# Attention scores on two row tiles of 64 rows with four masked key copies, and values by 4 products a group

**Profiler page.** One profiled execution on the slowest core, in us unless ns is written; L12 is line 12 of the kernel. 1 busy time (PEld: TensorE's weight loads), 2 busy tenths in 40 slices (PEclk: granted clock), 3 DMA queues, 4 the chain that ended last, 5 costly groups with the idle time before them and its releaser, 6 DMA issues. The chain is left out here.

```text
span 1250.8 us, 26334 instructions
## 1 busy us (share of the span) xinstructions
PE 1027.7 (82%) x10017; PEld 736.9 (59%) x10017; DVE 719.0 (57%) x2205; ACT 509.8 (41%) x784; POOL 506.3 (40%) x566
## 2 busy tenths in 40 slices
PE   6715888675878848999992679989999989989998
PEld 1103666543555525666661567878888778856665
DVE  7662788875666654877773544444444546335554
ACT  2434777442333324666662223332233435222222
POOL 4200466666665651555556643444333441001110
PEclk9957999867787878999996555565555779669999
DMA  8324444151111122333321100111110211013331
GB/s 262 143 61 151 146 145 139 45 187 47 39 45 40 44 73 84 119 127 119 124 97 59 35 26 27 30 31 33 32 31 27 86 40 30 18 35 103 94 88 41
DMA packets 67628, 97.13 MB, mean 78 GB/s; under 512 B 18768, under 2 KB 40336, under 8 KB 66736
## 3 DMA queue, kind: packets, MB, share of 16 engines
q1 hardware_dynamic: 55376, 77.74, 19.9%
q0 software_dynamic: 8192, 16.79, 4.4%
q10 hardware_dynamic: 3936, 0.92, 0.4%
HBM read 64.75 MB, written 30.67 MB: 76 GB/s over the span
## 5 line engine op out<-in xcount | busy, mean ns | idle before, releaser
L1742 DVE TENSOR_REDUCE split_table<-attn_psN 128x16 f32<-128x1024 f32 x62 | 75.9, 1223 | 155.2 <-PE attn_psN L1539 151.2
L1539 PE MATMUL attn_psN<-attn_keys,attn_queries 32*128 32x128 f32 x992 | 136.0, 406 | 23.2 <-DMA early_ctxT<-in_ctxT 10.7
L1684 ACT ACTIVATE split_table<-attn_psT 128x2048 f32<-128x2048 f32 x32 | 60.1, 1877 | 196.9 <-PE attn_psT L1560 196.9
L1539 PEld LDWEIGHTS attn_psN<-attn_keys,attn_queries 32*128 32x128 f32 x992 | 105.8, 281 | 56.9 <-issue 35.8
L1006 POOL TENSOR_TENSOR moe_h_lo<-moe_hid,moe_h_hi 128x512 f16<-128x512 f32 x78 | 90.6, 1161 | 105.6 <-ACT moe_h_hi L1161 100.6
L1573 PEld LDWEIGHTS attn_psO<-heads_vheads,split_table 128*64 128x64 f32 x2048 | 100.3, 200 | 13.4 <-issue 8.8
L1573 PE MATMUL attn_psO<-heads_vheads,split_table 128*64 128x18 f32 x2048 | 107.1, 257 | 0.0
L1258 DVE SCALAR_TENSOR_TENSOR moe_hid<-moe_psU,split_to_hidden,moe_act_g 128x512 f32<-128x512 f32 x110 | 81.1, 748 | 41.2 <-ACT moe_act_g L1155 41.0
L1155 ACT ACTIVATE moe_act_g<-moe_psG,split_unscale 128x512 f32<-128x512 f32 x110 | 75.6, 687 | 59.1 <-PE moe_psU L1090 43.9
L1556 PE MATMUL attn_psT<-attn_queries,attn_keys 32*128 32x128 f32 x1024 | 90.3, 433 | 4.3 <-DVE attn_shift L1758 3.6
L1556 PEld LDWEIGHTS attn_psT<-attn_queries,attn_keys 32*128 32x128 f32 x1024 | 78.1, 291 | 9.1 <-DVE attn_shift L1758 7.0
(11 more groups left out here) (263 smaller groups left out, 2592.7 us busy)
## 6 DMA issues: line engine op xcount, KB each, us to landing
mlstm_vals<-in_values SPq DMA_DIRECT2D x16, 544.0 KB, 3.4
mlstm_keys<-in_keys SPq DMA_DIRECT2D x16, 512.0 KB, 3.4
scratch_ys<-cell_h SPq DMA_DIRECT2D x26, 256.0 KB, 2.0
res_x<-in_x SPq DMA_DIRECT2D x16, 256.0 KB, 6.3
early_ctxT<-in_ctxT SPq DMA_DIRECT2D x16, 256.0 KB, 6.3
scratch_x<-split_table SPq DMA_DIRECT2D x16, 256.0 KB, 2.3
ffn_x<-scratch_x SPq DMA_DIRECT2D x32, 128.0 KB, 2.9
out<-raw_keys SPq DMA_DIRECT2D x32, 128.0 KB, 2.3
```

What stands on the lines that cost most here:

```text
L1539: ins = pe.matmul(bank[:, at:at + P], queries[g % 3][rows, b, :, :].rearrange("p n t -> p (n t)"), keys[g % 3][rows, b, :, :].rearrange("p ...
L1684: act.activation(probT[half][:, :, :, :].rearrange("p r b q -> p (r b q)"), psT[:, :], ACT.Exp).then_inc(prob_done, 1)
L1742: v.tensor_reduce(peak[:, :, 2 * i:2 * i + 2, :], plain_bank(g, i).rearrange("p (r b m t) -> p r b m t", r=HR, b=2, m=HM), AX.X, ALU.max). ...
```

**Starting point.**

| what | value |
|---|---|
| median of 3 runs | 1262.59 us (1262.53 to 1263.86) |
| profiled execution, its own time | 1252.59 us |
| span of the profile | 1250.8 us |
| TensorE matmul (PE) busy | 1027.7 us (82%) |
| TensorE weight load (PEld) busy | 736.9 us (59%) |
| VectorE (DVE) busy | 719.0 us (57%) |
| ScalarE (ACT) busy | 509.8 us (41%) |
| GpSimd (POOL) busy | 506.3 us (40%) |
| mean granted clock of TensorE | 0.784 |

**Computes.**

```python
q = _split_heads(query @ Wq.T + bq)
k = _split_heads(key @ Wk.T + bk)
v = _split_heads(value @ Wv.T + bv)
score = jnp.einsum('bhqd,bhkd->bhqk', q, k) * SCALE
attn = jax.nn.softmax(score, axis=-1)
out = jnp.einsum('bhqk,bhkd->bhqd', attn, v)
out = out.transpose(0, 2, 1, 3).reshape(query.shape[0], query.shape[1], D)
return out @ Wp.T + bp
```

**Change tried.** The attention uses row tiles of 64 partitions (`HR` 2 instead of 4), each with eight heads, told apart by two query copies and four key copies. `plain` is one call of four products with 256 columns in place of two halves of four products with 128. `scores` goes by quarters of a group instead of halves, over two pairs of key copies, so its bank `psT` has two banks instead of four. The freed banks give `values` two buffers (`psO`) and the heads' projection a bank of its own (`psB`). The order of the work on TensorE, ScalarE and VectorE is rewritten to quarters. In the routing the values of a group come from 4 products of 128 rows by 128 columns instead of 16 of 64 by 64; four transfers a group, issued by ScalarE, then move them to their partitions, and the context lies one group further to make room. Some buffers are laid over others (identity, third set of feed-forward weights, two of the inputs there).

```diff
             def project_k(g):
                 pe.wait_ge(v_raw, ONE + g)
-                pe.matmul(psKV[:, :], given.wk[:, :], given.ctxT[:, g * GROUP:(g + 1) * GROUP], start=True, stop=True).then_inc(k_full, 1)
+                pe.matmul(psKV[:, :], given.wk[:, :], given.ctxT[:, (g + 1) * GROUP:(g + 2) * GROUP], start=True, stop=True).then_inc(k_full, 1)
 
             def project_v(g):
                 pe.wait_ge(k_raw, ONE + g + 1)
-                for b in range(GB):
-                    at = (g * GB + b) * S
-                    for half in range(2):
-                        ins = pe.matmul(psKV[half * S:(half + 1) * S, b * S:(b + 1) * S], given.ctxT[:, at:at + S],
-                                        given.wv[:, half * S:(half + 1) * S], start=True, stop=True)
+                for t in range(TILES):
+                    at = (g + 1) * GROUP + t * P
+                    ins = pe.matmul(psKV[:, t * P:(t + 1) * P], given.ctxT[:, at:at + P], given.wv[:, :], start=True, stop=True)
...
+                staged, final = (given.ctxT[:, n * GROUP:(n + 1) * GROUP].rearrange("p (t n c) -> p t n c", t=TILES, n=2) for n in (g + 1, g))
                 act.wait_ge(v_full, ONE + g + 1)
-                act.activation(given.ctxT[:, g * GROUP:(g + 1) * GROUP], psKV[:, :], ACT.Copy).then_inc(v_raw, 1)
+                act.activation(given.ctxT[:, (g + 1) * GROUP:(g + 2) * GROUP], psKV[:, :], ACT.Copy).then_inc(v_raw, 1)
+                act.wait_ge(v_raw, ONE + g + 1)
+                act.wait_ge(v_moved, ONE + 16 * 4 * g)
+                for b2 in range(2):
+                    for half in range(2):
+                        act.dma_start(final[half * S:(half + 1) * S, :, b2, :], staged[b2 * S:(b2 + 1) * S, :, half, :]).then_inc(v_moved, 16)
...
-    HN, HM, HR = 2, 2, 4
+    HN, HM, HR = 2, 4, 2
     RH = D // HR
-    HALF = TILES // 2
...
+        psN, psT = r.ps("psN", [P, HR * 512]), r.ps("psT", [P, HR * 512])
+        psO = [r.ps(f"psO{c}", [P, 512]) for c in range(2)]
+        psF, psB = r.ps("psF", [P, 512]), r.ps("psB", [P, 512])
...
-            def plain(g, i, rh):
-                if rh:
-                    pe.wait_ge(half_plain, ONE + 4 * g + i + 1)
-                else:
-                    pe.wait_ge(q_done, ONE + g + 1)
-                    pe.wait_ge(k_done, ONE + g + 1)
-                    pe.wait_ge(peak_done, ONE + (4 * g + i if g else max(i - 1, 0)))
+            def plain(g, i):
+                pe.wait_ge(q_done, ONE + g + 1)
+                pe.wait_ge(k_done, ONE + g + 1)
+                pe.wait_ge(peak_done, ONE + (4 * g + i if g else max(i - 1, 0)))
+                if g and i == 0:
+                    pe.wait_ge(shift_done, ONE + g)
                 bank = plain_bank(g, i)
                 for b2 in range(2):
                     b = 2 * i + b2
-                    for half in range(2):
-                        rr = 2 * half + rh
+                    for rr in range(HR):
                         rows = slice(rr * RH, (rr + 1) * RH)
-                        at = half * 512 + (rh * 2 + b2) * P
-                        ins = pe.matmul(bank[:, at:at + P], queries[g % 3][rows, b, :, :].rearrange("p n t -> p (n t)"),
+                        ins = pe.matmul(bank[:, rr * 512 + b2 * HM * S:rr * 512 + (b2 + 1) * HM * S],
+                                        queries[g % 3][rows, b, :, :].rearrange("p n t -> p (n t)"),
                                         keys[g % 3][rows, b, :, :].rearrange("p m t -> p (m t)"), start=True, stop=True)
-                ins.then_inc(plain_done if rh else half_plain, 1)
+                ins.then_inc(plain_done, 1)
 
             def turn_peak(g):
                 pe.wait_ge(parts_done, ONE + g + 1)
-                pe.wait_ge(prob_done, ONE + 2 * g)
-                pe.matmul(psT[:, 0:P], parts[:, :, :, :, :].rearrange("p r w b m -> p (r w b m)"), identb[:, :],
+                pe.matmul(psN[:, 0:P], parts[:, :, :, :, :].rearrange("p r w b m -> p (r w b m)"), identb[:, :],
                           start=True, stop=True).then_inc(turned, 1)
 
-            def scores(g, half):
+            def scores(g, i):
                 pe.wait_ge(shift_done, ONE + g + 1)
-                pe.wait_ge(prob_done, ONE + 2 * g + half)
-                for bl in range(2 * HALF):
-                    b = 2 * HALF * half + bl
-                    for rr in range(HR):
-                        rows, at = slice(rr * RH, (rr + 1) * RH), rr * 512 + bl * P
-                        pe.matmul(psT[:, at:at + P], keys[g % 3][rows, b, :, :].rearrange("p m t -> p (m t)"),
-                                  queries[g % 3][rows, b, :, :].rearrange("p n t -> p (n t)"), start=True, stop=False)
-                    for rr in range(HR):
-                        rows, at = slice(rr * RH, (rr + 1) * RH), rr * 512 + bl * P
-                        ins = pe.matmul(psT[:, at:at + P], sel[rows, b, :], shift[rows, :], start=False, stop=True)
+                pe.wait_ge(prob_done, ONE + 4 * g + i)
+                for b2 in range(2):
+                    b = 2 * i + b2
+                    for mp in range(HM // 2):
+                        for rr in range(HR):
+                            rows = slice(rr * RH, (rr + 1) * RH)
+                            at = rr * 512 + (b2 * HM // 2 + mp) * P
+                            pe.matmul(psT[:, at:at + P], keys[g % 3][rows, b, 2 * mp:2 * mp + 2, :].rearrange("p m t -> p (m t)"),
+                                      queries[g % 3][rows, b, :, :].rearrange("p n t -> p (n t)"), start=True, stop=False)
+                        for rr in range(HR):
+                            rows = slice(rr * RH, (rr + 1) * RH)
+                            at = rr * 512 + (b2 * HM // 2 + mp) * P
+                            ins = pe.matmul(psT[:, at:at + P], sel[rows, b, mp, :], shift[rows, :], start=False, stop=True)
                 ins.then_inc(scores_done, 1)
 
             def values(g, i):
-                half, il = i // HALF, i % HALF
-                n_ = 2 * g + half
+                n_ = 4 * g + i
                 pe.wait_ge(prob_done, ONE + n_ + 1)
                 pe.wait_ge(v_done, ONE + g + 1)
-                pe.wait_ge(heads_done, ONE + n_)
+                if n_ >= 2:
+                    pe.wait_ge(heads_done, ONE + n_ - 1)
                 for at in range(HP1):
-                    rr, n = at // HN, at % HN
+                    rr, n, mp = at // 4, at // 2 % 2, at % 2
                     for b2 in range(2):
-                        col = (il * HP1 + at) * 2 * VW1
-                        ins = pe.matmul(psO[b2 * S:(b2 + 1) * S, col:col + 2 * VW1], probT[half][:, rr, 2 * il + b2, n * S:(n + 1) * S],
+                        ins = pe.matmul(psO[i % 2][b2 * S:(b2 + 1) * S, at * 2 * VW1:(at + 1) * 2 * VW1],
...
             def turn_heads(g):
-                pe.wait_ge(heads_done, ONE + 2 * g + 2)
-                if there(g + 3):
-                    pe.wait_ge(q_done, ONE + g + 4)
-                elif g:
+                pe.wait_ge(heads_done, ONE + 4 * g + 4)
+                pe.wait_ge(const_step, ONE + 8)
+                if g:
                     pe.wait_ge(out_done, ONE + g)
                 for t in range(TILES):
-                    ins = pe.transpose(psF[:, t * P:(t + 1) * P], heads[:, t, :], ident[:, :])
+                    ins = pe.transpose(psB[:, t * P:(t + 1) * P], heads[:, t, :], ident[:, :])
                 ins.then_inc(h_turned, 1)
 
             def project(g):
                 pe.wait_ge(headsT_done, ONE + g + 1)
                 for t in range(TILES):
-                    ins = pe.matmul(psF[:, t * D:(t + 1) * D], headsT[:, t * P:(t + 1) * P], wp[:, :], start=True, stop=True)
+                    ins = pe.matmul(psB[:, t * D:(t + 1) * D], headsT[:, t * P:(t + 1) * P], wp[:, :], start=True, stop=True)
                 ins.then_inc(projected, 1)
 
-            pe.matmul(psF[:, 0:D], bvs[:, :], wp[:, :], start=True, stop=True).then_inc(const_step, 1)
+            pe.matmul(psB[:, 0:D], bvs[:, :], wp[:, :], start=True, stop=True).then_inc(const_step, 1)
             turn(0)
             q_(0)
-            for first in (0, 2):
-                for rh in range(2):
-                    plain(0, first, rh)
-                    plain(0, first + 1, rh)
+            for i in range(TILES):
+                plain(0, i)
             turn(1)
             q_(1)
             turn_peak(0)
+            pe.wait_ge(sel_in, ONE + 16)
             for g in range(LAST):
                 now, one, two, was = there(g), there(g + 1), there(g + 2), there(g - 1)
                 if one:
-                    plain(g + 1, 0, 0)
+                    plain(g + 1, 0)
                 if now:
                     scores(g, 0)
                 if one:
-                    plain(g + 1, 0, 1)
+                    plain(g + 1, 1)
+                if now:
+                    scores(g, 1)
+                    values(g, 0)
+                if was:
+                    turn_heads(g - 1)
```

(155 more changed lines are left out.)

63 lines of the change are left out of this document (29 added, 34 removed).

**Outcome.** The kernel now needs 5.4% less time.

The kernel after the change takes 1197.4 us (median of 4 runs, 1196.68 to 1197.98) against 1263.22 us of the kernel before (4 runs beside it): a ratio of 0.946, 95% interval 0.9411 to 0.951.

A forecast was written before the change was run, and what follows sets the result against it. The prediction took TensorE, mostly at 1.2 GHz, to bound the attention. Minus 56 us there (3.5 us a group over 16 groups) and about 7 us less from the routing's value projection led to 1200 us, range 1150 to 1290.

The forecast's parts named there:

- TensorE and its clock bound the attention: Attention: TensorE busy 380.38 of 435.00 us at mean clock 0.59; a group takes 27.64 us slow, 15.48 us fast.
- The change adds 5.1 us a group at 1.2 GHz, 2.6 us at 2.4 GHz: Attention: score product rounds go from eight to sixteen a group, unmasked products unchanged; a group costs 32.7 or 18.1 us.
- About 85% of the groups at full clock, the rest slow throughout, half a microsecond of new waits: Attention: fuller array brings the clock back; a group averages 20.7 us, 3.5 us less.
- forecast mix: Attention: 0.85 of groups at 18.6 us, new waits included, and 0.15 at 32.7 us, averaging 20.7 us.
- The forecast of 56 us less for the attention: Attention: 3.5 us less a group over 16 groups, minus 56 us.
- Fewer value products in the routing are worth 7 us: Routing: value products go from 16 to 4 a group, perhaps half of 33.8 us busy goes, about 7 us reaches the end.
- The strongest other way, the clock staying down in every group: Attention: 8.5 us more a group over 16 groups, about 1390 us; a slower kernel was given 0.27.
- The total: Whole kernel: 1200 us, range 1150 to 1290; faster 0.68, same 0.05, slower 0.27.

**Why the prediction was right or wrong.**

The main cause of the outcome is TensorE's clock in the attention. There the granted clock (0.5 is 1.2 GHz, 1 is 2.4 GHz) rose from 0.61 to 0.86 on average, and fifteen groups took 327.2 instead of 375.8 us, although TensorE had more rounds of score products to do. It is the tile shape that did it: with row tiles of 64 rows in the old order and with the old PSUM banks the attention's clock was 0.91 and the kernel took 1188.33 us; with the new order and banks but row tiles of 32 rows, two at a time, so that the score products had the same rounds and columns and half of the rows were idle, the clock was 0.58 and the kernel took 1327.35 us.

- *TensorE and its clock bound the attention.* Right. The slow groups before the change had TensorE busy for 27.55 of 27.70 us at a clock of 0.50, so hardly any wait was there to remove, as this window of one such group shows (busy PE, PEld, DVE, ACT, POOL, clock, DMA share, GB/s):

```profile
930.50:958.20 27.70, 27.55 (x311) 22.96 (x309) 11.93 (x32) 9.13 (x10) 10.32 (x11) 0.50 0.11 30
```

  The Trainium skill ("TensorE: Matmul & The Clock Gate", section "Why this matters for your kernels") advises keeping TensorE busy without a break to get full throughput. By this trace that is not sufficient, as those groups stayed at 1.2 GHz. The same page of the Trainium skill says in its section "Part 3: Packing small matmuls — row/col tiling" that most of the array sits idle where a product uses fewer than 128 rows or columns. No run here measures the idle part of the array; what the run with 64 of 128 rows filled shows beside it is a lower clock, 0.58 against 0.86.
- *The change adds 5.1 us a group at 1.2 GHz, 2.6 us at 2.4 GHz.* Wrong in size. The score rounds did double, but the unmasked products, which the prediction left unchanged, became cheaper: as one call of four products with 256 columns they are 4.54 us busy in a group at full clock, 5.67 us before. A whole group at full clock went from 15.48 to 17.07 us, plus 1.6 us and not 2.6, and the 1.1 us of the unmasked products are about the difference. The price at 1.2 GHz was not met by a run: no group of the kernel after stayed there throughout.
- *About 85% of the groups at full clock, the rest slow throughout, half a microsecond of new waits.* Right in direction, wrong in form. Thirteen of the fifteen groups are at 1.2 GHz for a part of their time and come back in the same group; they last 21.28 to 24.58 us, and only the last two are at full clock throughout. A mean clock of 0.86 is 28% of the time at 1.2 GHz, against 24% in the forecast mix (0.15 x 32.7 of 20.7 us). The waits were mis-sized too: TensorE was idle for 1.74 us of the 22.27 us of a middle group, against 0.15 us in a slow group before. By an estimate, 17.07 us at full clock, half of the 6.9 us at 1.2 GHz and 1.6 us more of waits give 22.1 us for that group. In the mean a group took 21.8 us, 20.7 forecast; before the change 25.05 us, 24.2 assumed. The forecast of 56 us less for the attention stands beside 56.4 us measured from the first turned maximum to the last stage (48.6 us in the fifteen groups, 7.8 us behind them), in part because these errors cancel.
- *Fewer value products in the routing are worth 7 us.* Wrong in sign: the routing ended 4.8 us later. Their busy time on TensorE fell by only 7.2 us in all, the last copy of values came no earlier for it (481.47 us with 4 products and with 16), and the four transfers after the last values held ScalarE in front of the work that opens the second part. With the 16 products put back and no transfers the routing ended at 661.0 instead of 665.7 us, and the kernel took 1192.27 us. The step that failed is that it counted the products taken away and gave the transfers no cost.
- *The strongest other way, the clock staying down in every group.* It did not come. How real it was is seen from the kernel with half-filled rows, whose clock stayed at 0.58 and which took 1327.35 us; its groups of 29.8 us were shorter than the 32.7 us forecast for slow ones, but it is another kernel, with narrower unmasked products.
- *The total.* 1200 us forecast, 1197.4 us measured, and so close in part by luck. The routing lost 4.8 us where 7 us of gain were forecast, the start of the attention gained 3.7 us that no step named, and 10.4 us of the measured 65.8 lie in no trace, since the profiled execution of the kernel before, from which the prediction was worked out, was 10.6 us quicker than its median of 1263.22 us.

What stays open: why the clock falls in thirteen of the fifteen groups. The trace shows value products on both sides of the turned maximum and two waits, 0.40 and 0.65 us, ahead of the fall; with the old order and the same tile shape the mean clock was higher. No run changed these alone. Nor does a run separate the filled rows from the width of the unmasked products, which were 256 columns in both kernels with a high clock and 128 in the one with half-filled rows.

**What to carry to other kernels.**

Where TensorE is busy all the time and the granted clock still reads 0.5, look at the shape of the products, and count the rows that they fill side by side: here a shape with twice the rounds of score products and all 128 rows filled was faster than one with fewer rounds and unmasked products that fill half of the rows (1197.4 against 1263.22 us). Price a group at both clocks and take the share of each from the profile, since the clock can move more time than the products do. And give every transfer that a compute engine issues a cost of its own in that engine's queue, above all where it stands in front of the first work of the next part.

**What the runs showed of the hardware that was not expected.**

- Added work can be free: two more query products in each group, 2.1 to 4.2 us of TensorE, left the time of the kernel before at a ratio of 1.0039 (0.9986 to 1.0093), as the mean clock of the attention rose from 0.61 to 0.70.
- In one group of that run the clock that had come back during three full query products was down again behind a wait of 2.71 us for VectorE.
- The issue of one transfer of 64 KB within SBUF, the on-chip memory, held ScalarE's queue for 0.64 us (median of 64; 0.60 to 0.99 us).
- The kernel before, with the attention's clock mostly down, spread from 1262.53 to 1273.72 us over the 4 runs beside the result, and from 1249.51 to 1283.11 us over 13 later ones; the kernel after spread from 1196.68 to 1197.98 us over 4. That the clock makes the spread was not tested.
